# Routed experts of a mixture-of-experts layer: gather in two halves, one weight product per block, another order of the expert steps

### What is the reference?

```python
E, K = (32, 4)
F, FS = (176, 704)
CAP = 32
...
oh = jax.nn.one_hot(sel, E, dtype=jnp.int32)
pos = (jnp.cumsum(oh, axis=0) * oh).sum(-1) - 1
valid = (pos < CAP).astype(x.dtype)
posc = jnp.clip(pos, 0, CAP - 1)
xe = jnp.zeros((E, CAP, h), x.dtype).at[sel, posc].add(x[tok] * valid[:, None])
g = silu(jnp.einsum('ech,ehf->ecf', xe, Wg))
u = jnp.einsum('ech,ehf->ecf', xe, Wu)
ye = jnp.einsum('ecf,efh->ech', g * u, Wd)
y_pair = ye[sel, posc] * (w * valid)[:, None]
out = shared.at[tok].add(y_pair)
```

### What does the change do?

The slot matrices are built and gathered by halves of the slots: first the slots 0 to 511 for all token tiles, then the others, each half with its own signal and its own two copies to `xeT`. The products for the slot weights come after both halves, with the high and low parts side by side in one moving operand of 64 columns, and have a signal of their own. The GpSimd copy `xg` is gone; the up-projections read `xeT`. The transposes of a group (`turn_gu`) stand ahead of the next group's up-projections, and the orders of ScalarE and VectorE follow suit. The wait for the last weighted result stands after the first transposes of the combination.

```diff
...
-            chain(dve.tensor_copy(sh.w_hi[:], w_tok[:]))
-            dve.tensor_tensor(sh.w_lo[:], w_tok[:], sh.w_hi[:], ALU.subtract)
+            chain(dve.tensor_copy(sh.w_parts[:, :, 0, :], w_tok[:]))
+            dve.tensor_tensor(sh.w_parts[:, :, 1, :], w_tok[:], sh.w_parts[:, :, 0, :], ALU.subtract)

...
@@ -1529,50 +1527,44 @@
                 sp.dma_start(x_out[:, n], x[:, n]).then_inc(stored, 16)
             sp.wait_ge(stored, 16 * NT)
 
-        @block.gpsimd
-        def _(pool):
-            pool.wait_ge(xeT_ready, 4)
-
-            for q in range(QN):
-                if q >= 2:
-                    pool.wait_ge(up_done, q - 1)
-                pool.tensor_copy(xg[q % 2][:], xeT[:, :, q * 128:(q + 1) * 128]).then_inc(xg_ready, 1)
-
         @block.tensor
         def _(pe):
-            for n in range(NT):
-                pe.wait_ge(slots_ready, n + 1)
-                for c in range(2):
-                    for part, hp in enumerate((sh.h_hi, sh.h_lo)):
-                        for k in range(2):
+            for k in range(2):
+                for n in range(NT):
+                    pe.wait_ge(slots_ready, NT * k + n + 1)
+                    for c in range(2):
+                        for part, hp in enumerate((sh.h_hi, sh.h_lo)):
                             m = pe.matmul(gather[:, c, k * 512:(k + 1) * 512], hp[:, n, c * 128:(c + 1) * 128],
                                           slots[:, n, k * 512:(k + 1) * 512], start=(n == 0 and part == 0),
                                           stop=(n == NT - 1 and part == 1))
+                m.then_inc(gathered, 1)
+            for n in range(NT):
                 for q in range(QN):
-                    for part, wp in enumerate((sh.w_hi, sh.w_lo)):
-                        m = pe.matmul(w_ps[:, q, part * E:(part + 1) * E], slots[:, n, q * 128:(q + 1) * 128], wp[:, n],
-                                      start=(n == 0 and q == 0 and part == 0), stop=(n == NT - 1), skip_group_check=True)
-            m.then_inc(gathered, 1)
+                    m = pe.matmul(w_ps[:, q, :], slots[:, n, q * 128:(q + 1) * 128], sh.w_parts[:, n].rearrange("p k e -> p (k e)"),
+                                  start=(n == 0 and q == 0), stop=(n == NT - 1), skip_group_check=True)
+            m.then_inc(weighted, 1)
 
             def up(q):
 
                 par, w_up = q % 2, sh.w_up[q % len(sh.w_up)]
-                pe.wait_ge(xg_ready, q + 1)
+                pe.wait_ge(xeT_ready, 2 if q < QN // 2 else 4)
                 pe.wait_ge(sh.loaded[q % len(sh.w_up)], LOADS * (q // len(sh.w_up) + 1))
                 if q > 1:
                     pe.wait_ge(gu_ready, q - 1)
                 for e in range(4):
                     for c in range(2):
-                        m = pe.matmul(up_ps[par][32 * e:32 * e + 32, 0:2 * F], xg[par][:, c, 32 * e:32 * e + 32],
+                        m = pe.matmul(up_ps[par][32 * e:32 * e + 32, 0:2 * F], xeT[:, c, q * 128 + 32 * e:q * 128 + 32 * e + 32],
                                       w_up[:, c, e], start=(c == 0), stop=(c == 1))
                 m.then_inc(up_done, 1)
 
-            def down(q):
-                w_down = sh.w_down[q % len(sh.w_down)]
+            def turn_gu(q):
                 pe.wait_ge(gu_ready, q + 1)
                 for k in range(2):
                     m = pe.transpose(turn_ps[0:FH, k * 128:(k + 1) * 128], gu[:, k * FH:(k + 1) * FH], ident[:])
                 m.then_inc(turned, 1)
+
+            def down(q):
+                w_down = sh.w_down[q % len(sh.w_down)]
                 pe.wait_ge(guT_ready, q + 1)
                 if q > 0:
                     pe.wait_ge(ye_chain, 2 * q)
@@ -1585,13 +1577,13 @@
 
             up(0)
             for q in range(QN):
+                turn_gu(q)
                 if q + 1 < QN:
                     up(q + 1)
                 down(q)
 
             st = [turn_ps[:].bitcast(BF16), up_ps[0].bitcast(BF16)]
             out_ps = [down_ps, w_ps_flat]
-            pe.wait_ge(ye_ready, QN)
             for n in range(NT + 1):
                 if n < NT:
                     if n >= 2:
@@ -1602,6 +1594,8 @@
                 if n >= 1:
                     k = n - 1
                     pe.wait_ge(st_ready, k + 1)
+                    if k == 0:
+                        pe.wait_ge(ye_ready, QN)
                     if k >= 2:
                         pe.wait_ge(out_ready, k - 1)
                     for q in range(QN):
@@ -1613,9 +1607,9 @@
         @block.scalar
         def _(act):
             sh.load(act, a, 5)
-            act.wait_ge(gathered, 1)
-            for c in range(2):
-                for k in range(2):
+            for k in range(2):
+                act.wait_ge(gathered, k + 1)
+                for c in range(2):
                     act.activation(xeT[:, c, k * 512:(k + 1) * 512], gather[:, c, k * 512:(k + 1) * 512], ACT.Copy).then_inc(xeT_ready, 1)
 
             def silu(q, par):
@@ -1628,9 +1622,9 @@
 
             silu(0, 0)
             for q in range(QN):
+                ev_gu(q, q % 2)
                 if q + 1 < QN:
                     silu(q + 1, (q + 1) % 2)
-                ev_gu(q, q % 2)
             st = [turn_ps[:].bitcast(BF16), up_ps[0].bitcast(BF16)]
             for n in range(NT):
                 act.wait_ge(st_turned, n + 1)
@@ -1650,12 +1644,14 @@
 
             dve.tensor_copy(ident_b[:], ident[:])
             chain(dve.tensor_scalar(iota1[:], sh.iota[:, 0:CAP], 1.0, None, ALU.add))
-            for n in range(NT):
-                dve.tensor_tensor(slots[:, n].rearrange("p (e c) -> p e c", c=CAP),
-                                  iota1[:].unsqueeze(1).broadcast_to([128, E, CAP]),
-                                  sh.place[:, n].unsqueeze(2).broadcast_to([128, E, CAP]), ALU.is_equal).then_inc(slots_ready, 1)
-
-            dve.wait_ge(gathered, 1)
+            for k in range(2):
+                half = slice(E // 2 * k, E // 2 * (k + 1))
+                for n in range(NT):
+                    dve.tensor_tensor(slots[:, n].rearrange("p (e c) -> p e c", c=CAP)[:, half],
+                                      iota1[:].unsqueeze(1).broadcast_to([128, E // 2, CAP]),
+                                      sh.place[:, n, half].unsqueeze(2).broadcast_to([128, E // 2, CAP]), ALU.is_equal).then_inc(slots_ready, 1)
+
+            dve.wait_ge(weighted, 1)
             dve.wait_ge(loaded, 16)
             chain(dve.tensor_tensor(w_mine[:], w_ps.rearrange("p q (k e) -> p q k e", k=2),
                                     own[:].unsqueeze(2).broadcast_to([128, QN, 2, E]), ALU.mult))
@@ -1668,6 +1664,8 @@
             def weigh(q):
 
                 dve.wait_ge(down_done, q + 1)
+                if q > 0:
+                    dve.wait_ge(ye_ready, q)
                 dve.tensor_tensor(ye, down_ps[:, 0:D], w_slot[:, q:q + 1].broadcast_to([128, D]), ALU.mult).then_inc(ye_chain, 1)
                 dve.wait_ge(ye_chain, 2 * q + 1)
                 dve.tensor_copy(ye_hi[:, q], ye).then_inc(ye_chain, 1)
@@ -1676,9 +1674,9 @@
 
             gate(0, 0)
             for q in range(QN):
-                weigh(q)
                 if q + 1 < QN:
                     gate(q + 1, (q + 1) % 2)
+                weigh(q)
             out_ps = [down_ps, w_ps_flat]
             for n in range(NT):
                 dve.wait_ge(combined, n + 1)
```

More of the change, by code:

```diff
@@ L1119, in __init__ @@
         self.place = sb("place", [128, NT, E])
-        self.w_hi = sb("w_hi", [128, NT, E], BF16)
-        self.w_lo = sb("w_lo", [128, NT, E], BF16)
+        self.w_parts = sb("w_parts", [128, NT, 2, E], BF16)
         self.iota = env.iota
@@ L1473, in routed_experts @@
         xeT = sb("xeT", [128, 2, E * CAP])
-        xg = [sb(f"xg{i}", [128, 2, 128]) for i in range(2)]
         act_g = [sb(f"act_g{i}", [128, F]) for i in range(2)]
@@ L1500, in routed_experts @@
         gathered = sem("gathered")
+        weighted = sem("weighted")
         xeT_ready = sem("xeT_ready")
-        xg_ready = sem("xg_ready")
         up_done = sem("up_done")
```

### Where does the old version spend its time?

How to read it: one execution, slowest core, us unless ns; L and a number is a source line. 1 busy time by engine, 2 the same in 40 slices (tenths; PEclk the granted TensorE clock), 3 DMA queues, 4 the chain that set the end, 5 groups by cost and what they waited for, 6 DMA issues and landing times. The chain is left out here.

```text
span 1441.9 us, 65483 instructions
## 1 busy us (share of the span) xinstructions
PE 1378.0 (96%) x29992; PEld 935.7 (65%) x29999; DVE 848.5 (59%) x1391; ACT 721.9 (50%) x1098; POOL 513.0 (36%) x682
## 2 busy tenths in 40 slices
PE   4899999999999999999999999999998999999969
PEld 2436766777666666667766666667666776456428
DVE  6567676666666776666676666776665324412431
ACT  2526666666666666665666666666564424100013
POOL 2334444444444444444444444444442112000000
PEclk9989999999999999999999999999999867999989
DMA  6133333333333333333333334333313048000341
GB/s 130 36 89 72 68 68 73 79 73 70 74 81 84 72 67 68 68 69 77 78 69 69 72 73 93 71 68 68 67 47 111 3 120 182 1 0 21 105 121 52
DMA packets 250386, 104.87 MB, mean 73 GB/s; under 512 B 210240, under 2 KB 241792, under 8 KB 250112
## 3 DMA queue, kind: packets, MB, share of 16 engines
q1 hardware_dynamic: 244730, 96.29, 29.9%
q10 hardware_dynamic: 5382, 4.40, 1.1%
HBM read 95.73 MB, written 4.91 MB: 70 GB/s over the span
## 5 line engine op out<-in xcount | busy, mean ns | idle before, releaser
L708 ACT ACTIVATE a_pt<-score 128x896 f32<-128x896 f32 x384 | 352.3, 918 | 256.1 <-PE score L485 131.0
L485 PE MATMUL score<-a_q_max,a_kT 32*128 32x112 f32 x6144 | 447.9, 284 | 2.1 <-ACT a_pt L708 1.4
L466 PE MATMUL wide<-a_kT,a_q_cur 32*112 32x512 f32 (+1 forms) x1536 | 419.4, 622 | 7.8 <-ACT a_pt L708 6.0
L912 DVE TENSOR_REDUCE a_m_part<-wide 112x2 f32<-112x1024 f32 x256 | 312.5, 1221 | 178.6 <-PE wide L466 174.3
L485 PEld LDWEIGHTS score<-a_q_max,a_kT 32*128 32x128 f32 x6144 | 379.1, 189 | 4.2 <-ACT a_pt L708 4.0
L787 POOL TENSOR_TENSOR a_sq<-kc 128x512 f32<-128x512 f32 x192 | 217.2, 1131 | 349.8 <-ACT kc L722 281.8
L540 PE MATMUL acc<-a_pt,a_v 128*32 128x56 f32 x12288 | 236.0, 218 | 2.3 <-issue 2.2
L466 PEld LDWEIGHTS wide<-a_kT,a_q_cur 32*112 32x112 f32 x1536 | 105.5, 170 | 181.1 <-issue 151.5
L914 DVE TENSOR_REDUCE a_m_part<-wide 112x2 f32<-112x920 f32 x128 | 142.6, 1114 | 124.4 <-PE wide L475 124.4
L540 PEld LDWEIGHTS acc<-a_pt,a_v 128*32 128x32 f32 x12288 | 177.4, 111 | 46.8 <-issue 4.4
L442 PE MATMUL key<-wv,a_yT 128*32 128x256 f32 x3008 | 202.6, 382 | 0.0
(11 more groups left out here) (243 smaller groups left out, 1668.7 us busy)
## 6 DMA issues: line engine op xcount, KB each, us to landing
a_r_wide<-a_r_rows SPq DMA_DIRECT2D x256, 175.8 KB
y<-in_ctx_dram SPq DMA_DIRECT2D x128, 184.0 KB
w_up<-in_Wg_dram SPq DMA_DIRECT2D x12, 352.0 KB
w_up<-in_Wu_dram SPq DMA_DIRECT2D x12, 352.0 KB
w_down<-in_Wd_dram SPq DMA_DIRECT2D x12, 352.0 KB
a_r_rows<-a_r SPq DMA_DIRECT2D x96, 23.2 KB, 1.7
y<-in_ctx_dram SPq DMA_DIRECT2D x128, 1.5 KB
y<-in_ctx_dram SPq DMA_DIRECT2D x128, 2.0 KB
```

What stands on the lines that cost most here:

```text
L466: m = pe.matmul(ps[0:PR, j % 2, 0:w], q_cur[n.par][r, g, :], kT[n.par][g][r, c * BANK:c * BANK + w], start=True, stop=True)
L485: m = pe.matmul(score[:, j % 2, k * PR:(k + 1) * PR], kT[it.par][g][r, t * 128:(t + 1) * 128], q_max[g][r, 0, :], start=True, stop=(t < KT ...
L708: act.activation(pt[e % 2][:].rearrange("p j k q -> p j (k q)"), score[:, :, 0:4 * PR], ACT.Exp).then_inc(probs_done, 1)
L912: ins = dve.tensor_reduce(m_part[g][0:PR, pairs, c], ps[0:PR], AX.X, ALU.max)
```

### How fast was the old version?

| what | us |
| --- | --- |
| time before, median of 3 runs | 1441.77 (1436.72 to 1444.98) |
| profiled execution, its own time | 1443.68 |
| its span | 1441.9 |
| TensorE busy in the span | 1378.0 (96%) |
| slot matrices start, VectorE | 1330.53 |
| gather and slot weights, TensorE busy from 1332 to 1363 | 30.63 of 31, granted clock 0.94 |
| group steps, TensorE busy from 1368 to 1389 | 16.13 of 21, granted clock 0.94 |
| from 1389 to 1395 | 1.24 of 6, granted clock 0.67 |
| from 1395 to 1405 | 6.21 of 10, granted clock 0.67 |
| combination, from 1405 to 1442 | 33.91 of 37, granted clock 0.91 |
| DMA from 1368 to 1389 | 185 GB/s, 0.76 of the engines' time |

### What was expected?

The prediction took TensorE to bound the gather and the last group's weight loads to bound the steps; 5.4 us ahead of the last up-projections plus 3.7 us behind the wait gave 9.1 us, so 1432.7 us, range 1428.0 to 1437.5.

### Did it help?

Run time went down by 1.1%.

| what | before | after |
| --- | --- | --- |
| time, median of 4 runs each | 1442.83 us (1436.72 to 1444.98) | 1426.86 us (1412.92 to 1429.78) |
| ratio, with its 95% interval | | 0.989 (0.9844 to 0.9937) |
| profiled execution, its own time | 1443.68 us | 1428.98 us |
| its span | 1441.9 us | 1427.2 us |
| TensorE busy in the span | 1378.0 us | 1370.6 us |

The kernel became 1.1% faster, about 16 us (9 to 22.5 us by the interval); the forecast was 9 us. In both traces the first slot matrix starts at nearly the same time, 1330.53 and 1330.69 us, so the 14.7 us between the two spans arise in the part that was changed.

A forecast was written before the change was run, and what follows sets the result against it.

The forecast's parts named there:

- In the gather stage TensorE bounds: Gather stage: TensorE is busy nearly throughout; half-size slot matrices (about 0.6 us each) come faster than their four products (about 0.87 us).
- Start of the gather: Gather stage: TensorE can start about 0.6 us earlier, after half of the first 1.24 us slot matrix.
- Slot weights: Gather stage: 8 products of twice the columns take about 0.22 instead of 0.39 us per tile, some 2.4 us over 14 tiles.
- Copies by ScalarE and GpSimd ahead of the first up-projections: Between gather and first up-projections: copies of 2.07 and 0.41 us hide behind the second half's products, worth about 2.5 us.
- The first group gains nothing from the new order: First group: its transposes now wait for SiLU and gate, so its down-projections end only about 5.4 us earlier, at 1366.5 us.
- That wait just grows: Ahead of the last up-projections: the 4.76 us wait for weights grows at the same DMA rate; they start about 5.4 us earlier.
- From the last up-projections to the first combination: Behind the wait for the last weights: the new order shortens 12.7 us to an estimated 9.0 us, a gain of 3.7 us.
- The way to the other side: All 14 combinations: the longer wait leaves TensorE's clock low, 3.59 rather than 1.75 us each, 24 us more, ending near 1457 us.

### Why the prediction fell short

**The size was off: 9.1 us were forecast, 16 us came (14.7 between the two traces), and 1426.86 us lies under the forecast range of 1428.0 to 1437.5.** The gains that were forecast came, close to their size. The step that failed was to take the durations in the old trace as properties of the work. "In the gather stage TensorE bounds", the prediction said, and then it subtracted only the products, copies and waits that go; a gain from the clock stood at nothing. But TensorE ran part of that stage, the second up-projections and the first combination at half clock, and the change ended those stretches too. In the traces they are 1.5, some 1.2 and 2.0 us of the 5.8 us by which the 14.9 us of the changed part exceed the forecast; another 1.4 us are a shorter loading of the last weights, which differs by up to 2.3 us from trace to trace, and 0.4 us of what was forecast did not come.

**The main cause** is the gather stage: gathering by halves, the single block of weight products, and the copies hidden behind the second half. With the new gather alone, under the old order of the steps, the kernel took 1431.45 us against 1440.96, ratio 0.9921 (0.9889 to 0.9954); up to the first up-projections the traces show 28.36 us instead of 35.34. The rest is the order behind the last weights: from the last up-projections to the end 42.0 us instead of 47.3 in the changed kernel, and 40.2 with the new order alone. In the whole time the new order alone is not certain to gain, with a ratio of 0.9982 (0.9956 to 1.0008). Added, the traces of the two halves give 9.0 and 7.0 us, near the 14.9 us of the whole.

Point by point:

- Start of the gather, 0.6 us forecast from the first slot matrix of half the size: 0.53 us (first product 0.98 instead of 1.51 us after the first slot matrix begins).
- Slot weights, 2.4 us forecast from 8 products a tile in place of 16: about 2.3 us. One block of 112 products took 3.27 us, 29.2 ns for each; before, 14 blocks took 5.5 us together, and 16 products of half the columns took 0.39 us, 24.4 ns for each. The Trainium skill, page "TensorE: Matmul & The Clock Gate", section "Wait — 56ns, not 53.3ns?", gives columns divided by 2.4 GHz plus 2.5 ns, and a floor of about 25 ns however few the columns. By that rule half the number of products at twice the columns saves where the products are at the floor; the trace agrees with both figures (29.2 ns at 64 columns, 24.4 ns at 32).
- Copies by ScalarE and GpSimd ahead of the first up-projections, 2.5 us forecast: the 2.6 us in which TensorE stood idle for them are gone. (These three terms add up to 5.5 us; the forecast had 5.4.)
- Not forecast, the clock at the gather's start: about 1.5 us. The old trace shows a granted clock of 0.50 from 1334 to 1336 us, after 2.70 us in which TensorE stood idle. With that idle time filled by unused products the old gather and its weight products took 29.8 us instead of 31.2; with the changed gather started 0.72 us later, after 2.89 us of idle time, the half clock came back and cost 1.69 us. The changed kernel starts after 2.17 us and keeps the full clock. So the half-size first slot matrix, booked at 0.6 us, was worth some 2 us.
- "The first group gains nothing from the new order", with its transposes behind SiLU and the gate: right about the order, which delayed it by 0.35 us (4.89 us with both changes, 4.54 us with the new gather and the old order), wrong about the group. It gained 1.15 us because the second up-projections no longer follow an idle stretch and run at the full clock, 1.34 instead of 2.36 us.
- "That wait just grows", of the wait for the last group's weights: right. The steps shrank to 2.6 us and the wait grew from 4.76 to 7.07 us. With these loads left out and the last two groups computed from weights already there, the chain was 11.3 us shorter. The loading itself took 21.27 us instead of 22.65, which was not forecast; in six traces with these loads it took 20.3 to 22.7 us, under either order (the shortest with the old one), so it is no gain of the change.
- From the last up-projections to the first combination 9.0 instead of 12.7 us were forecast from the new order: 9.40 us, a gain of 3.3 instead of 3.7 us. This stretch differs from trace to trace, 12.7 to 13.8 us in three with the old order and 7.6 to 9.4 us in three with the new one.
- Not forecast, the first combination at the full clock: 1.92 instead of 3.59 us, with what follows a gain of 2.0 us. In three traces with the old order it took 2.60 to 3.59 us, in three with the new one and the loads 1.92 us each. That it goes with the order is shown; which idle stretch of the old order kept the clock down there was not tried apart.
- The way to the other side, a longer wait that holds the clock down through all combinations, did not happen. The clock did fall to 0.50 in the 7.07 us wait and stayed there up to 1394 us, through the last two group steps, but came back as the first combination began (0.94 from 1394 to 1396 us).

### What carries over to other kernels?

Before pricing a change from a trace, look at the granted clock of every stretch that the change touches: a product that runs at half clock there may cost half once an idle stretch ahead of it is shorter or filled (the second up-projections went from 2.36 to 1.34 us). Idle time of TensorE was paid twice here, once as waiting and once as 1 to 2 us of half clock behind it. Shortening the steps of a loop that waits for a load only lengthened the wait here; the new order still paid for what lies behind the load.

### What did the runs show of the hardware?

TensorE's granted clock fell to half (1.2 of 2.4 GHz) not in the idle stretches of 2.6 to 2.9 us but a little behind them, when the engine was at work again: in the kernel before, still 1.00 from 1330 to 1332 us, 0.75 in the next two us, 0.50 from 1334 to 1336 us. All four idle stretches of 2.6 to 2.7 us ahead of the gather or of the first up-projections, two in the old trace and two in that of the new order with the old gather, were followed by half clock, and so was the one that the late start made in the changed kernel; none of the three traces with 2.17 us of idle time ahead of the gather (the changed kernel, the new gather with the old order, the changed kernel without reloads) showed a fall there. But the length of the idle stretch alone does not decide it. With the new order and the old gather, 2.19 us of idle time ahead of the up-projections of group 6 were followed by half clock (0.52 from 1390 to 1392 us); and in the last steps of the kernel before the clock, back at 1.00 from 1398 to 1400 us, fell to 0.82 in the next two us and to 0.50 from 1402 us on, with idle stretches of only 1.61 and 0.47 us there. What else decides is open. In the longer waits it fell within the wait: in the 4.76 us wait of the kernel before, from 1389.80 us on, it was 0.50 from 1392 to 1394 us. Products that nobody uses made the old kernel's routed part shorter, by 2.7 us up to the end of the first down-projections. The Trainium skill, page "TensorE: Matmul & The Clock Gate", section "Part 1: The HAM clock gate (the "warmup" mystery)", has the throttled clock as the default state, which activity releases, and names two states, of 1.2 and 2.4 GHz. The trace agrees: where the granted clock holds still here, it is 0.50 or 1.00, and it came back while TensorE was at work (1.00 from 1396 us in the changed kernel).
